# Loading W2 of the last four experts, and small tables, at another point of a two-layer kernel's DMA queue

## The chip, the cores and the metric

The kernel runs on one core of a Trainium2 chip. The metric is the device time of one execution in microseconds. The kernel before has a median of 1398.03 us over three runs (1396.85, 1399.25, 1398.03).

## The reference

Two layers, each an attention block and an expert block with residuals, on x of shape (2, 2048, 256) in f32. The first layer has linear attention and a capacity-based mixture of 8 experts. The second layer, whose end the change touches, is this (cut):

```python
x = x + ga * _L1_attn_ref(h, ...)          # causal linear attention, q/k/v by two-layer MLPs, layer norm
h = _layernorm(x, axis=-1) * (1 + cb) + sb
x = x + gb * _L1_ffn_ref(h, ...)

def _L1_ffn_ref(x, centroids, gamma, beta, W1, b1, W2, b2):
    def _sublayer(xs, g, b, W1e, b1e, W2e, b2e):
        mu = jnp.mean(xs, axis=-1, keepdims=True)
        var = jnp.mean(jnp.square(xs - mu), axis=-1, keepdims=True)
        h = (xs - mu) * jax.lax.rsqrt(var + EPS) * g + b
        return xs + jax.nn.relu(h @ W1e.T + b1e) @ W2e.T + b2e
    feats = x.reshape(-1, x.shape[-1])
    scores = jax.lax.stop_gradient(feats @ centroids.T)
    expert = jnp.argmax(scores, axis=1)
    onehot = jax.nn.one_hot(expert, E, dtype=feats.dtype)
    alpha = jax.nn.sigmoid(jnp.sum(feats * centroids[expert], axis=-1, keepdims=True))
    ys = jax.vmap(_sublayer, in_axes=(None, 0, 0, 0, 0, 0, 0))(feats, gamma, beta, W1, b1, W2, b2)
    y = jnp.einsum('te,etd->td', onehot, ys)
    out = alpha * y + (1.0 - alpha) * feats
```

Each of the 4096 tokens goes to the one expert with the best score. There are 8 experts with W1 of 256 x 1024 and W2 of 1024 x 256, 1 MB each.

## The kernel before

**Second attention.** The tokens are worked in 8 groups of 512 (G = 8, 4 tiles of 128 each). On every engine the helper steps() runs step(0) and step(1), four steps in a loop, step(6), step(7), and step(8). Step g projects group g+1, computes scores and state of group g, normalises its output into X, and finishes the features of group g-1: normalised (feat_n), multiplied with the centroids (logits), and stored to feat_dram. SyncE's part is store_step(g): store_base(g) stores the residual of group g-1 from X to the output, and then the features of group g-1 go to feat_dram once ScalarE's tanh of the best score is in. ao_ready counts TensorE's last matmul (L2088) of each tile's attention output, logit_made counts VectorE's copies of the logits (L1475), feat_stored and base_stored count landed stores.

**Routing tables.** After the last group VectorE, ScalarE and TensorE turn the chosen experts into a list of 39 blocks of 128 slots, each block with one expert: expert_of (L1584) is the block's expert, slot_from (L1594) and slot_to (L1597) are the token numbers to gather and to scatter.

**Expert stage.** For each of the 39 blocks GpSimd gathers 128 feature rows (L701, four blocks ahead), TensorE turns them (L2117), VectorE scales them with gamma and beta (L1618), TensorE multiplies with W1 (L2127, 32 matmuls), ScalarE applies the relu (L919), TensorE multiplies with W2 (L2150, 16 matmuls), VectorE adds o_b2 and gates (L1633 to L1641), and GpSimd adds the rows to the output (L707). W1 of a block's expert is loaded by SyncE per block (L525, w1_now, four places). W2 of all eight experts lies in one tile, e_w2, [128, 8, 8, 256], and TensorE waits for all eight (ew2_in) once, between the first layer and the second of block 0.

**Memory.** e_w2 shares its place with tiles of the second attention. The first four experts (EARLY = 4) have a place of their own (w2_early) and are loaded at the start of the attention (L494). Behind them lie xa, aT, midT, score, aqT, akT and others: expert 4 covers xa and aT (aT also holds the turned features for the logits, featT), experts 5 to 7 cover midT, score, aqT and akT, which the attention output needs last. In the kernel before these four are loaded after all stores of the attention have landed (L519). The tables gamma_col, beta_col and b1_cols lie in no shared place; o_b2 shares its place with groups 0 and 1 of X. VectorE waits for all four (l1_small) once, ahead of block 0. The profile calls w1_now w_now, e_w2 e_w, and o_b2 o_b.

Of the kernel before, what the change touches and what calls it, by code (L numbers as in the profile page):

```python
# [13 lines left out]
def program(nc, d, out):  # L14
# [5 lines left out]
    P = 128  # L20
    B, N, C = 2, 2048, 256
    T = B * N // P
    TB = T // B
    GT = 4
    G = T // GT
# [5 lines left out]
    E, F = 8, 1024  # L31
# [17 lines left out]
    with ctx:  # L49
        def sb(name, shape, dt=f32, on=ctx):  # L50
            return on.enter_context(nc.sbuf_tensor(name, shape, dt))

        def sem(name):
            return ctx.enter_context(nc.semaphore(name))
# [9 lines left out]
        o_b2 = sb("o_b2", [P, E, C], on=l1f)  # L64
# [29 lines left out]
        gamma_col, beta_col = sb("gamma_col", [P, K, E]), sb("beta_col", [P, K, E])  # L94
        b1_cols = sb("b1_cols", [P, E, M])
# [119 lines left out]
        EARLY = 4  # L215
# [25 lines left out]
        e_w2 = sb("e_w2", [P, E, M, C])  # L241
# [55 lines left out]
        sc_ready, sc_made, kvs_ready, state_made, ao_ready = sem("sc_ready"), sem("sc_made"), sem("kvs_ready"), sem("state_made"), sem("ao_ready")  # L297
        lnb_added, ln_scaled, fg_step = sem("lnb_added"), sem("ln_scaled"), sem("fg_step")
        fT_ready, fT_made, rl_ready, logit_made = sem("fT_ready"), sem("fT_made"), sem("rl_ready"), sem("logit_made")
        feat_stored, base_stored = sem("feat_stored"), sem("base_stored")  # L300
        ew2_in, l1_small = sem("ew2_in"), sem("l1_small")
# [35 lines left out]
        def steps(eng, step):  # L337

            step(0)  # L340
            step(1)
            with eng.Fori(0, 2) as i:
                for u in range(2):
                    step(2 * i + 2 + u, u)
            for g in range(6, G):
                step(g)
            return step(G)

        def norms(g):

            at = isinstance(g, int)
            if at and g == 0:
                return None, NL0 + 2, None, NL0 + 3
            if at and g > G - 3:
                n = NL0 + 4 * (G - 2) + 3 * (g - (G - 2))
                return n, None, n + 1, n + 2
            n = NL0 + 4 * g
            return n, n + 1, n + 2, n + 3
# [18 lines left out]
        def _(sp):  # L378
# [117 lines left out]
            def store_base(g):  # L496
                sp.wait_ge(fg_step, 2 * g)
                sp.dma_start(out_v[:, bass.ds((g - 1) * GT, GT)], X[:, bass.ds((g - 1) * GT, GT)]).then_inc(base_stored, 16)

            def store_step(g, u=None):  # L500
                if isinstance(g, int) and g == 0:
                    return
                if not (isinstance(g, int) and g == G):
                    store_base(g)
                sp.wait_ge(xn_made, GT * (norms(g)[2] + 1))
                sp.wait_ge(tanh_made, g)
                sp.dma_start(feat_v[:, bass.ds((g - 1) * GT, GT)], feat_n[:]).then_inc(feat_stored, 16)

            steps(sp, store_step)
            sp.wait_ge(feat_stored, 16 * G)  # L510
            sp.wait_ge(base_stored, 16 * (G - 1))

            sp.dma_start(gamma_col[:], d['gamma']).then_inc(l1_small, 16)
            sp.dma_start(beta_col[:], d['beta']).then_inc(l1_small, 16)
            sp.dma_start(b1_cols[:], d['b1_1']).then_inc(l1_small, 16)
            sp.dma_start(o_b2[:], d['L1_ffn_b2'].rearrange("(a e) c -> a e c", a=1).to_broadcast([P, E, C])).then_inc(l1_small, 16)
            sp.wait_ge(logit_made, G)
            for e in range(EARLY, E):
                sp.dma_start(e_w2[:, e], d['ew2'][:, e]).then_inc(ew2_in, 16)  # L519
            sp.wait_ge(s_step, SLOTS1)  # L520
            def load_block(n, a, i):
                if not (isinstance(n, int) and n < OB):
# [1669 lines left out]
```

## Time and profile before

| | us |
|---|---|
| median of three runs | 1398.03 |
| profiled execution | 1399.16 |
| its span | 1397.4 |
| TensorE busy | 1280.8 (92%) |
| VectorE busy | 840.5 (60%) |
| ScalarE busy | 597.3 (43%) |
| GpSimd busy | 401.4 (29%) |
| mean granted TensorE clock | 0.953 |

The profile is one execution. A time of an instruction is its start from the start of the span. Busy times say how much an engine worked, not what the end waited for; the chain of work that ended last says that. A landing is the time from the issue of a transfer to its completion. DMA share is the mean busy share of the core's 16 DMA engines, and PEclk is the granted clock of TensorE, 1.00 for 2.4 GHz and 0.50 for 1.2 GHz.

### The profile page before, as it was taken

The numbers are of one execution on the slowest core, as the hardware profiler recorded it, in microseconds if no ns is written. First come the engines' busy times: TensorE is split into PE (matmuls) and PEld (weight loads), VectorE is DVE, ScalarE is ACT, GpSimd is POOL, SyncE is SP. The second block draws the span as 40 slices with busy tenths as digits, with TensorE's granted clock in tenths as the row PEclk, the third lists the DMA queues.
The fourth block names the chain that finished last, engine by engine and source line by source line (L and its number), as shares of the span: only waits on it lengthen the run. The fifth ranks groups of instructions, "written<-read, shape, count | busy, mean of one in ns | idle before, by whom it ended". The sixth has DMA issues, their size and how long they took to land.

```text
span 1397.4 us, 23976 instructions
## 1 busy us (share of the span) xinstructions
PE 1280.8 (92%) x7884; PEld 1066.2 (76%) x7885; DVE 840.5 (60%) x2524; ACT 597.3 (43%) x1366; POOL 401.4 (29%) x322
## 2 busy tenths in 40 slices
PE   7989889878999999999998999999972599999996
PEld 4557545668999999999995566666662599999995
DVE  5467377885887767666555277778668333333332
ACT  3332223236777877777862332222211233322331
POOL 1000000012655655655643011111001133333332
PEclk9999899987999999999999999999995699999998
DMA  7001300024445544544654100000002866566650
GB/s 252 0 0 61 124 1 1 29 84 134 129 103 135 130 104 134 133 120 111 169 116 132 64 18 28 31 31 30 31 16 85 327 186 179 167 178 184 186 155 7
DMA packets 84211, 143.42 MB, mean 103 GB/s; under 512 B 13648, under 2 KB 69568, under 8 KB 77984
## 3 DMA queue, kind: packets, MB, share of 16 engines
q1 hardware_dynamic: 63328, 115.95, 24.0%
q0 software_dynamic: 20800, 26.44, 10.7%
q8 instruction: 43, 0.70, 0.2%
q14 instruction: 40, 0.33, 0.1%
HBM read 112.79 MB, written 30.49 MB: 103 GB/s over the span
## 4 chain that ended last, share of the span: by engine, by line
PE 70%; issue 23%; DVE 3%; ACT 2%; DMA 1%; POOL 1%; POOLq 0%; DVEq 0%; SPq 0%; ACTq 0%
PE bank L1932 13%; PE bank L1879 13%; PE bank L2127 10%; PE bank L2150 10%; PE bank L1988 6%; PE bank L2082 2%; PE bank L1997 2%; PE bank L2004 2%; PE bank L1992 2%; PE bank L2086 2%; PE bank L1862 1%; PE bank L1870 1%; PE bank L2048 1%; PE bank L2088 1%; PE bank L2058 1%
## 5 line engine op out<-in xcount | busy, mean ns | idle before, releaser
L586 POOL TENSOR_TENSOR rstd<-var_eps,half 128x4 f32<-128x4 f32 x48 | 57.2, 1191 | 563.2 <-DVE var_eps L1011 563.2
L649 POOL DMA_INDIRECT acc_dram<-y_out,put_tok x80 | 141.0, 1762 | 167.0 <-DVE y_out L1315 155.1
L1358 DVE TENSOR_TENSOR hid_lo<-hid,hid_hi 128x258 fp32r<-128x258 f32 (+1 forms) x256 | 109.3, 427 | 130.7 <-ACT hid L837 128.7
L919 ACT ACTIVATE o_midT<-bank,o_b 128x128 f32<-128x128 f32 x312 | 85.2, 382 | 206.2 <-DVE o_b L1610 189.4
L833 ACT ACTIVATE hid_hi<-bank,b_now 128x258 fp32r<-128x258 f32 (+1 forms) x256 | 123.3, 482 | 91.5 <-PE bank L1932 88.3
L1932 PE MATMUL bank<-pT_hi,w_hi 128*128 128x256 f32 (+1 forms) x512 | 150.9, 295 | 4.2 <-DVE pT_lo L1287 2.3
L2127 PE MATMUL bank<-oT,w_now 128*128 128x128 f32 x1248 | 147.6, 277 | 0.0
L1879 PE MATMUL bank<-hid_hi,w_hi 128*128 128x256 f32 (+1 forms) x512 | 147.6, 288 | 0.0
L1932 PE MATMUL bank<-pT_hi,w_lo 128*128 128x256 f32 (+1 forms) x512 | 146.2, 286 | 0.0
L1932 PE MATMUL bank<-pT_lo,w_hi 128*128 128x256 f32 (+1 forms) x512 | 145.8, 285 | 0.0
L1879 PE MATMUL bank<-hid_lo,w_hi 128*128 128x256 f32 (+1 forms) x512 | 144.9, 283 | 0.0
L1879 PE MATMUL bank<-hid_hi,w_lo 128*128 128x256 f32 (+1 forms) x512 | 144.8, 283 | 0.0
L2127 PEld LDWEIGHTS bank<-oT,w_now 128*128 128x128 f32 x1248 | 144.5, 194 | 0.1
L2150 PE MATMUL bank<-e_w,o_midT 128*128 x624 | 141.0, 379 | 0.0
L2150 PEld LDWEIGHTS bank<-e_w,o_midT 128*128 128x128 f32 x624 | 115.7, 190 | 14.1
L837 ACT ACTIVATE hid<-bank,b_now 128x258 f32<-128x258 f32 (+1 forms) x256 | 122.5, 479 | 0.0
L707 POOL DMA_INDIRECT y_dram<-o_out,slot_to x39 | 61.9, 1587 | 180.7 <-DVE o_out L1641 175.3
L639 POOL DMA_INDIRECT picked<-norm_dram,pick_tok x80 | 97.3, 1216 | 37.9 <-issue 23.5
L1932 PEld LDWEIGHTS bank<-pT_hi,w_hi 128*128 128x128 f32 x512 | 98.3, 192 | 5.2 <-DVE pT_lo L1287 2.4
L1932 PEld LDWEIGHTS bank<-pT_lo,w_hi 128*128 128x128 f32 x512 | 98.4, 192 | 0.0
L1932 PEld LDWEIGHTS bank<-pT_hi,w_lo 128*128 128x128 f32 x512 | 98.0, 191 | 0.0
L1879 PEld LDWEIGHTS bank<-hid_hi,w_hi 128*128 128x128 f32 x512 | 97.0, 190 | 0.2
(288 smaller groups left out, 2528.8 us busy)
## 6 DMA issues: line engine op xcount, KB each, us to landing
w_now<-ew_in SPq DMA_DIRECT2D x39, 1024.0 KB, 6.1
w_raw<-L_ffn_w_in SPq DMA_DIRECT2D x32, 1024.0 KB, 5.2
e_w<-ew_in SPq DMA_DIRECT2D x8, 1024.0 KB, 10.7
feat_dram<-feat_n SPq DMA_DIRECT2D x8, 514.0 KB, 3.3
norm_dram<-xn SPq DMA_DIRECT2D x8, 512.0 KB, 3.0
acc_dram<-X SPq DMA_DIRECT2D x8, 512.0 KB, 4.1
y_dram<-X SPq DMA_DIRECT2D x8, 512.0 KB, 2.9
X<-L_attn_x_in SPq DMA_DIRECT2D x1, 2048.0 KB, 17.9
```

What stands on the lines that cost most here:

```text
L639: nc.gpsimd.indirect_dma_start(out=picked[0:n, q % 2, j], out_offset=None, in_=norm_dram[q // (RUNS // B)], in_offset=rows_at(pick_tok, q, ...
L649: nc.gpsimd.indirect_dma_start(out=acc_dram, out_offset=rows_at(put_tok, q, j), in_=y_out[0:n, q % 2, j], in_offset=None, bounds_check=B * ...
L707: nc.gpsimd.indirect_dma_start(out=out, out_offset=bass.IndirectOffsetOnAxis(ap=slot_to[:, n:n + 1], axis=0), in_=o_out[:, n % 2], in_offs ...
L833: nc.scalar.activation(hid_hi[:, m, 0:n], bank[2 + m % 3][:, 0:n], ACT.Gelu, bias=b_now[:, v, m:m + 1]).then_inc(hid_hi_made, 1)
L837: nc.scalar.activation(hid[:, m % 4, 0:n], bank[2 + m % 3][:, 0:n], ACT.Gelu, bias=b_now[:, v, m:m + 1]).then_inc(hid_made, 1)
L919: nc.scalar.activation(o_midT[:, u, m], bank[1 + m // 2][:, (m % 2) * P:(m % 2 + 1) * P], ACT.Relu, bias=o_b1[:, u, m:m + 1]).then_inc(o_m ...
L1358: nc.vector.tensor_tensor(hid_lo[:, m, 0:n], hid[:, m % 4, 0:n], hid_hi[:, m, 0:n].bitcast(f32), ALU.subtract).then_inc(hid_lo_made, 1)
L1879: last = nc.tensor.matmul(bank[6 + c][:, 0:n], w[:, v, 1, at_c], h[:, m, 0:n], start=m == 0 and a == 0, stop=m == M - 1 and a == 2)
L1932: here = nc.tensor.matmul(bank[2 + m % 3][:, 0:n], w[:, v, 0, k * F + m * P:k * F + (m + 1) * P], p[:, r, k, 0:n], start=k == 0 and a == 0 ...
L1988: last = nc.tensor.matmul(bank[2 + i % 2][:], a_w1[:, a, k, m * P:(m + 1) * P], aT[:, k], start=k == 0, stop=k == K - 1)
L2127: last = nc.tensor.matmul(bank[1 + m // 2][:, (m % 2) * P:(m % 2 + 1) * P], w1_now[:, a, k, m * P:(m + 1) * P], oT1[:, u, k], start=k == 0 ...
L2150: last = nc.tensor.matmul(bank[5 + u][:, 0:C], o_midT[:, u, m], e_w2[:, bass.ds(e, 1), m].rearrange("p e c -> p (e c)"), start=m == 0, sto ...
```

## The change

The loads of W2 for experts 4 to 7 move into SyncE's last store step. Experts 5, 6 and 7 are issued when ao_ready has its last count, and expert 4 when logit_made has its last count; both stand ahead of the store of the last feature group. The loads of gamma, beta and b1 move ahead of the store steps. The load of o_b2 now comes right after the store steps, ahead of the two waits for landed stores. The waits that stood ahead of the W2 loads (all stores landed, logit_made) are still there for the W1 loads of the expert stage, except that of logit_made, which now stands inside the last store step.

```diff
@@ -497,26 +497,32 @@
+            def late_w2(experts):
+                for e in experts:
+                    sp.dma_start(e_w2[:, e], d['ew2'][:, e]).then_inc(ew2_in, 16)
+
             def store_step(g, u=None):
                 if isinstance(g, int) and g == 0:
                     return
+                if isinstance(g, int) and g == G:
+                    sp.wait_ge(ao_ready, GT * G)
+                    late_w2(range(EARLY + 1, E))
+                    sp.wait_ge(logit_made, G)
+                    late_w2(range(EARLY, EARLY + 1))
                 if not (isinstance(g, int) and g == G):
                     store_base(g)
                 sp.wait_ge(xn_made, GT * (norms(g)[2] + 1))
                 sp.wait_ge(tanh_made, g)
                 sp.dma_start(feat_v[:, bass.ds((g - 1) * GT, GT)], feat_n[:]).then_inc(feat_stored, 16)
 
-            steps(sp, store_step)
-            sp.wait_ge(feat_stored, 16 * G)
-            sp.wait_ge(base_stored, 16 * (G - 1))
-
             sp.dma_start(gamma_col[:], d['gamma']).then_inc(l1_small, 16)
             sp.dma_start(beta_col[:], d['beta']).then_inc(l1_small, 16)
             sp.dma_start(b1_cols[:], d['b1_1']).then_inc(l1_small, 16)
+            steps(sp, store_step)
             sp.dma_start(o_b2[:], d['L1_ffn_b2'].rearrange("(a e) c -> a e c", a=1).to_broadcast([P, E, C])).then_inc(l1_small, 16)
-            sp.wait_ge(logit_made, G)
-            for e in range(EARLY, E):
-                sp.dma_start(e_w2[:, e], d['ew2'][:, e]).then_inc(ew2_in, 16)
+            sp.wait_ge(feat_stored, 16 * G)
+            sp.wait_ge(base_stored, 16 * (G - 1))
+
             sp.wait_ge(s_step, SLOTS1)
```

## Rows read from the trace of the kernel before

**Rows 1.** Page, part 4: the chain that ended last, by engine.

```profile
PE 70%; issue 23%; DVE 3%; ACT 2%; DMA 1%; POOL 1%; POOLq 0%; DVEq 0%; SPq 0%; ACTq 0%
```

**Rows 2.** The same chain in order of time, 1090 to 1111: start, length, what.

```profile
1090.43 0.21 DVE slot_to L1597
...
1091.23 7.17 DMA o_in<-feat_dram,slot_from
...
1100.25 0.24 DVE oT L1618
1100.62 0.66 PE bank L2117 x2
1101.28 5.40 PE bank L2127 x32
...
1106.90 3.57 PE bank L2127 x32
1110.47 3.46 PE bank L2150 x16
```

**Rows 3.** Issues, KB, us to landing: W2 from 1078.7; issued 1083.8, 1093.0, 1073.5.

```profile
DMA to landing us min/median/max: 6.9/9.9/12.7
...
w_now<-ew_in SPq DMA_DIRECT2D x1, 1024.0 KB, 11.6
...
o_in<-feat_dram,slot_from POOLq DMA_INDIRECT x1, 6.4
...
feat_dram<-feat_n SPq DMA_DIRECT2D x1, 514.0 KB, 3.4
```

**Rows 4.** Stretches: us, busy (x) by engine, PEclk, DMA share, GB/s.

```profile
1065.00:1070.00 5.00, 2.91 (x13) 2.52 (x13) 3.66 (x16) 1.19 (x2) 1.01 (x1) 0.50 0.00 0
...
1089.00:1091.00 2.00, 0.16 (x5) 0.04 (x2) 1.60 (x8) 0.00 (x0) 0.00 (x0) 0.50 1.04 438
...
1104.00:1105.00 1.00, 1.00 (x7) 1.00 (x6) 0.00 (x0) 0.27 (x2) 0.00 (x0) 0.50 1.10 459
1105.00:1106.00 1.00, 1.00 (x11) 1.00 (x11) 0.00 (x0) 0.53 (x3) 0.00 (x0) 1.00 0.74 291
```

**Rows 5.** Landings of 1350 to 1358, last gather (1357.87) last; and all gathers' issues.

```profile
w_now<-ew_in SPq DMA_DIRECT2D x1, 1024.0 KB, 4.8
...
o_in<-feat_dram,slot_from POOLq DMA_INDIRECT x1, 4.9
...
o_in<-feat_dram,slot_from POOLq DMA_INDIRECT x1, 3.6
...
L701 POOL DMA_INDIRECT o_in<-feat_dram,slot_from x39: 944/987/1482, 1091.2 to 1357.9; - x39
```

**Rows 6.** Timeline of SyncE's issues: start, us from first to last, line.

```profile
756.95 3.62 SPq L494 DMA_DIRECT2D e_w<-ew_in  x4
823.54 0.40 SPq L498 DMA_DIRECT2D y_dram<-X  x1
...
1060.32 13.53 SPq L507 DMA_DIRECT2D feat_dram<-feat_n  x2
...
1078.71 2.05 SPq L519 DMA_DIRECT2D e_w<-ew_in  x4
1083.82 1.48 SPq L525 DMA_DIRECT2D w_now<-ew_in  x2
1093.05 0.41 SPq L498 DMA_DIRECT2D y_dram<-X  x1
```

**Rows 7.** Timeline of the engines at the end of the attention.

```profile
1049.26 0.70 PE L2088 MATMUL bank<-av_tok,score 128*128 128x256 f32 x2 [0.94 <-DVE score L1499]
...
1069.80 1.38 DVE L1020 TENSOR_SCALAR feat_n<-feat,mean,rstd 128x256 f32<-128x256 f32 x4 [1.19 <-POOL rstd L586]
...
1072.74 0.19 DVE L1475 COPY logit<-bank 128x32 f32<-128x32 f32 x1 [1.56 <-PE bank L2048]
```

**Rows 8.** Line L1447 in all steps: ns min/median/max, first and last start.

```profile
L1447 DVE TENSOR_TENSOR a_out<-feat,row x8: 1218/1222/1226, 821.0 to 1090.5; 128x1024 f32<-128x1024 f32 x8
```

## Prediction

> **What bounds the kernel now.** I read the chain that ended last first. Most of it is TensorE [rows 1], so a change to DMA issue can only pay where the chain leaves TensorE. Then I read the same chain in order of time around the place where the four moved loads are issued [rows 2]. There the reader is to see one foreign piece: after the routing tables are finished (slot_to, 1090.43), GpSimd issues the gather of block 0 at 1091.23 and everything waits 7.17 us for its rows. After that come two turns with a VectorE step between them (L2117, L1618, L2117), and from 1101.28 TensorE is not released by anything else: 3.57 and 3.46 us and a short turn for each block, 39 blocks, to the end. Whatever makes block 0 start earlier moves this whole stage, since nothing in it waits.
>
> Next the landings [rows 3] and the transfer share [rows 4]. The four W2 loads of 1 MB are issued from 1078.7 on and land up to 12.7 us later, so the last is in at about 1080.3 + 12.7 = 1093.0. The first W1 load behind them, issued at 1083.8, takes 11.6 us and is in at 1095.4; the second is in about 2.4 us later (1 MB at the 438 GB/s of [rows 4] is 2.39 us), near 1098. So when the gather is issued the 16 DMA engines have some 7 us of work in hand, about 3 MB. TensorE's wait for W2 itself costs nothing: it stands after block 0's first layer, which ends at 1106.7, and W2 is in at 1093.0.
>
> What would a gather cost without that work? Late in the stage there is a gather with the last W1 load beside it, 4.9 us, and one issued when no load is in flight, 3.6 us [rows 5]. The gathers of blocks 0 and 1 took 7.17 [rows 2] and 6.4 [rows 3].
>
> **The change part by part.**
>
> W2 of experts 5 to 7 is now issued in the last store step, after ao_ready has its last count. SyncE gets to that wait only when it has issued the feature store at 1060.32 [rows 6]; the last attention matmul L2088 had started at 1049.26 and took 0.70 [rows 7], so the wait is met. Three issues follow at about 1060.8 to 1062.3. The DMA engines do nothing between 1065 and 1070 [rows 4] and three loads need 3 x 2.4 = 7.2 us, so they are in by about 1071. In the queue they stand behind the feature store of 1060.32. VectorE must see that store complete before it writes feat_n again at 1069.80 [rows 7]; a store of this size takes 3.4 us [rows 3], so it is in at 1063.7, with 6.1 us to spare. Cost: nothing.
>
> W2 of expert 4 waits for the last logits copy, which ends at 1072.93 [rows 7], and is issued at about 1073.0. Queued behind that wait on SyncE is only the last feature store. Its two issues before and now are at 1060.32 and at 1060.32 + 13.53 - 0.38 = 1073.47 [rows 6]; ahead of the second there is now one more issue of about 0.45 us, begun at the same time, so it shifts by 0.1 at most. Its data stand behind 1 MB: 3.4 + 2.4 us, landed near 1079.4. Waiting for it are SyncE (until the expert table is ready, and its next issue is at 1083.82 [rows 6]) and GpSimd's first gather at 1091.23 [rows 2]. Both come later by 4 us or more. Cost: nothing. The 1 MB of o_b2 goes behind it and is in near 1082, before the W1 load of 1083.82, so at 1083.8 the queue is empty.
>
> The three small tables go ahead of the store steps: 3 issues of about 0.45 us, directly behind the early W2 loads (4 issues, 756.95 to 760.57), and the next issue on SyncE is at 823.54 because it waits for VectorE [rows 6]. 62.97 us of waiting hide 1.4 us of issue. If that cover were gone they would cost 1.4 us once. GpSimd's queue is passed by nothing: no instruction of its own is moved.
>
> Does the traffic slow the engines? The end of the attention now runs beside full-rate loads. The same VectorE operation of 128x1024 took 1218 to 1226 ns in all eight places [rows 8], the last of them at 1090.5 beside a full DMA share [rows 4]. I take zero.
>
> Now the sum at block 0. The two W1 loads start alone at 1083.82. A lone one takes 4.8 us [rows 5]: in at 1088.6, the second at 1091.0. They are no longer late for anything; what is late next is the gather again. The first gather is issued at 1091.23 as before and meets an almost empty set of engines. From 3.6 us [rows 5] and 0.5 us for its longer issue (the longest of the 39 occupied GpSimd for 1.48 us and I take it for this one, the median is 0.99 [rows 5]) I get 4.1 us, landed at 1095.3 instead of 1098.4: 3.1 us. From there to the second turn is 1100.62 - 1098.4 = 2.2 us (turn, gate, modulation), so the second turn is ready at 1097.5. It also needs the second gather, issued at 1093.02. The base store of 0.5 MB is issued at 1093.05 [rows 6] and W1 of block 2 follows, so this one is not alone: bounds are 3.6 and 6.4 us, landed between 1096.6 and 1099.4. Nearest is the gather with one load beside it, 4.9 us (1097.9), but at its first half only the smaller store is in flight, so I take 4.5 us: 1097.5, just when the modulation is ready. The second turn is at 1097.5 instead of 1100.62. **Gain 3.1 us.** Bounds of the sum: 6.4 us for the second gather gives 1.2 us; both at 3.6 us (first landed at 1094.8, next step at 1097.0) gives 3.6; below 3.6 for both reaches 4.5.
>
> TensorE's clock: at 1104 it is granted 0.50, at 1105 it is 1.00 [rows 4], which is why block 0's first layer took 5.40 us where the next took 3.57 [rows 2]. I move this stretch as it stands. The rise may fall otherwise against the matmuls; each microsecond more at the low level costs 0.5 us, so I allow 1 us either way.
>
> What a rule of the Trainium skill would make of it. In "DMA: Bandwidth & Descriptors", section "Anatomy of one DMA — SWDGE (gpsimd) path", a GpSimd-issued DMA is put at about 2.0 us plus its bytes at 436 GB/s; for the 0.13 MB of a gather that is 2.3 us, an estimate by that page, and it would put the gain above 4.5 us. The one gather that I found beside no load took 3.6 us [rows 5], so I sum with the row. Against the change speaks the section "Queues, rings and completion order": a completion count lands only after every earlier write of that DMA engine, whatever queue it came from. By that, the second gather also waits for what the base store has in front of it; the loaded 6.4 us of [rows 3] fit it. It is the second rival below.
>
> **From the sum to the time.** Profiled execution 1399.16 with a span of 1397.4, so 1.8 us lie around it. Span after: 1397.4 - 3.1 = 1394.3, that execution 1396.1. The median of the three runs lies 1.1 below the profiled one (1398.03), so I predict 1398.03 - 3.1 = **1394.9 us**.
>
> **The rivals.**
>
> 1. *A larger gain.* Both gathers faster than the row at 3.6 us, and the clock rise falls well: 3.6 to 4.9 us, some 1393.7. For it: 3.6 us was measured beside a running scatter, which the first gather doesn't have. Against: the DVE operations of 1.22 us and the longer issue stay. Chance 0.13.
>
> 2. *The second gather takes the place of the first.* The base store and the W1 load behind it keep it at 5.5 to 6.4 us: turn at 1098.5 to 1099.4, gain 1.2 to 2.1, 1396.4. For it: gathers beside one W1 load take 4.9 us or more. Against: the 3 MB in front are gone. Chance 0.19.
>
> 3. *The gather's time isn't the load.* If 6 to 7 us are its own cost at this place, or if the loads are not issued before 1073 and so aren't earlier in effect (the change doesn't do what it says), the gain is 0 to 0.6: 1397.7. Against: 3.6 us in [rows 5] and the idle engines of [rows 4]. Chance 0.08.
>
> 4. *The burst holds back the feature store of 1060.32.* If it is only reported complete with the three loads behind it (1060.7 + 3.4 + 7.2 = 1071.3), VectorE's feat_n (1.38 us) ends at 1072.7 instead of 1071.2, still ahead of the logits copy at 1072.74 [rows 7]. It would have to land after 1074.4 to give the 3.1 us back. It stands within the forecast.
>
> 5. *Slower.* TensorE starts block 0 earlier but stays at 0.50 longer. In 1065 to 1070 it worked 2.91 of 5.00 us without being granted more [rows 4]. If the turns and the first layer, fed in pieces, leave it at the low level for all of blocks 0 and 1, first layer and second are doubled: 3.46 + 2 x 3.57 = 10.6 us of matmuls more at half speed, 10.6 more time, less the 3.1, so up to 1402. It decides from 6.2 us more at the low level on (0.5 x 6.2 = 3.1). Against: the first layer is 32 matmuls without a gap, as before. Chance of ending slower by over 0.2%: 0.04.
>
> **How the numbers follow.** Forecast, a gain of 2.1 to 3.6 us: 0.56. The rivals 1, 2, 3 and 5 hold 0.13, 0.19, 0.08 and 0.04. A measurement of this kernel can tell about 0.2%, 2.8 us, from no change (the three runs before lie 2.4 us apart), and the forecast lies right above that bound, so it splits: faster by over 0.2% gets 0.35 of the 0.56, all of rival 1 and a little of rival 2 by scatter between runs, 0.50; slower 0.05; the rest, 0.45, is within 0.2%. The range takes rivals 1 and 2 in and the scatter of the runs: 1392.9 to 1397.6; it leaves out rivals 3 and 5 and the far end of 1.
>
> **What would show it.** Four W2 issues at about 1060.8 to 1062.3 and 1073.0; a DMA share near 1 between 1062 and 1070; nothing queued at 1091.2; W1 of block 0 landing in 4.8 us instead of 11.6; the first gather in 4.1 instead of 7.17; the first layer of block 0 from about 1098.2; the later blocks as long as before. It is wrong if the first gather still takes 6 us, if the second turn waits for the second gather beyond 1098.5, if slot_to comes later than 1090.4, or if the first layer of block 0 takes more than 6.4 us.

## The result, and the profile after

The changed kernel takes 1395.37 us (median of 16 runs, 1393.49 to 1396.75) beside 1398.89 for the kernel before (16 runs in the same comparison, 1396.33 to 1401.98). The ratio is 0.9977 with a 95% interval of 0.9969 to 0.9984. That is 2.2 to 4.3 us of gain; the two medians lie 3.5 apart. The forecast was 1394.9, from a gain of 3.1 and a kernel before at 1398.03, the median of its first three runs.

The profiled span is 1393.4 us, 4.0 less than before. Not all of this is the change: slot_to starts at 1089.63 instead of 1090.43, so 0.8 us lies in the stages ahead. It is scatter: in a second profile of the same changed kernel slot_to starts at 1090.91, and over all kernels below between 1088.14 and 1090.91. I therefore count everything from slot_to on. The chain after, in order of time (start, length, what), answers to [rows 2]:

```profile
1089.63 0.21 DVE slot_to L1603
...
1090.43 1.48 POOL o_in L707
...
1092.22 4.92 DMA o_in<-feat_dram,slot_from
...
1097.19 0.69 PE bank L2123 x2
1097.88 4.84 PE bank L2133 x32
...
1102.93 3.57 PE bank L2133 x32
1106.50 3.46 PE bank L2156 x16
```

The 7.17 us of the first gather are gone from the chain. What stands there is the second gather, issued at 1092.22. From slot_to to the second turn it is 7.56 us, before it was 1100.62 - 1090.43 = 10.19. From slot_to to block 0's second layer it is 16.87 us, before 20.04. From there on every block takes what it took: 286.9 us from block 0's second layer to the end of the span, before (1397.4 - 1110.47) and after (1393.4 - 1106.50).

SyncE's issues after (start, us from first to last) answer to [rows 6]:

```profile
754.01 3.61 SPq L494 DMA_DIRECT2D e_w<-ew_in  x4
757.66 0.43 SPq L518 DMA_DIRECT2D gamma_col<-gamma_in  x1
...
758.61 0.43 SPq L520 DMA_DIRECT2D b_cols<-b_in  x1
821.43 0.40 SPq L498 DMA_DIRECT2D y_dram<-X  x1
...
1059.95 12.54 SPq L502 DMA_DIRECT2D e_w<-ew_in  x4
1072.67 0.40 SPq L516 DMA_DIRECT2D feat_dram<-feat_n  x1
1073.11 0.51 SPq L522 DMA_DIRECT2D o_b<-L_ffn_b_in  x1
1083.10 1.49 SPq L531 DMA_DIRECT2D w_now<-ew_in  x2
1092.25 0.41 SPq L498 DMA_DIRECT2D y_dram<-X  x1
```

The stretches (us, busy and count by engine, PEclk, DMA share, GB/s) answer to [rows 4]: the transfers are now where the engines were idle, and behind the issue of the first gather, at 1090.43, there is next to nothing.

```profile
1060.00:1065.00 5.00, 0.00 (x0) 0.00 (x0) 4.86 (x19) 0.00 (x0) 1.18 (x1) 0.50 0.92 287
1065.00:1070.00 5.00, 3.71 (x17) 3.32 (x17) 3.66 (x17) 1.19 (x2) 1.01 (x1) 0.50 1.00 419
...
1091.00:1092.00 1.00, 0.00 (x0) 0.00 (x0) 1.00 (x1) 0.00 (x0) 0.91 (x1) 0.50 0.02 8
```

Landings after, to [rows 3] (KB, us): the W1 load of block 0 (11.6 before), the second gather (6.4 before) and the last feature store (3.4 before). The last line is the first turn, from the timeline.

```profile
w_now<-ew_in SPq DMA_DIRECT2D x1, 1024.0 KB, 4.5
...
o_in<-feat_dram,slot_from POOLq DMA_INDIRECT x1, 4.9
...
feat_dram<-feat_n SPq DMA_DIRECT2D x1, 514.0 KB, 7.5
...
1093.88 0.66 PE L2123 MATMUL bank<-ident,o_in 128*128 128x128 f32 x2 [5.52 <-DMA o_in<-feat_dram,slot_from]
```

### The profile page after: what moved, and what is told of

It reads as the page before. It is cut to its first block, busy times and chain, and to the rows that moved or that the text cites. A ratio compares the mean times of both kernels' runs of the same rounds, so it can differ in the third digit from the quotient of the medians.

```text
span 1393.4 us, 23976 instructions
## 1 busy us (share of the span) xinstructions
PE 1280.0 (92%) x7884; PEld 1064.6 (76%) x7885; DVE 840.6 (60%) x2524; ACT 597.0 (43%) x1366; POOL 401.5 (29%) x322
## 4 chain that ended last, share of the span: by engine, by line
PE 70%; issue 23%; DVE 3%; ACT 2%; POOL 1%; DMA 1%; POOLq 0%; DVEq 0%; SPq 0%; ACTq 0%
PE bank L1938 13%; PE bank L1885 13%; PE bank L2133 10%; PE bank L2156 10%; PE bank L1994 6%; PE bank L2088 2%; PE bank L2003 2%; PE bank L2010 2%; PE bank L2092 2%; PE bank L1998 2%; PE bank L1868 1%; PE bank L1876 1%; PE bank L2054 1%; PE bank L2094 1%; PE bank L2064 1%
```

## The experiments

All kernels are read by the same four numbers, in us, each from one profiled execution: first turn, second turn and start of block 0's second layer, counted from the start of slot_to, and the length of block 0's first layer. The ratio is the device time over that of the kernel before on the same chip, from 6 to 16 runs of each changed kernel. Two kernels have one run each, and a single run tells no difference of this size.

| kernel | first turn | second turn | first layer | second layer | ratio (95%) |
|---|---|---|---|---|---|
| before | 8.11 | 10.19 | 5.40 | 20.04 | |
| changed | 4.25 | 7.56 | 4.84 | 16.87 | 0.9977 (0.9969 to 0.9984) |
| changed, again | 4.33 | 7.66 | 4.82 | 16.96 | 0.9980 (0.9970 to 0.9991) |
| tables alone | 5.26 | 8.63 | 5.98 | 19.09 | 0.9978 (0.9970 to 0.9987) |
| W2 alone | 4.24 | 7.80 | 4.73 | 17.00 | 0.9981 (0.9972 to 0.9989) |
| five extra loads | 7.39 | 9.47 | 5.75 | 19.67 | 1.0003 (0.9994 to 1.0011) |
| all W2 late | 8.74 | 10.82 | 5.55 | 20.82 | 0.9999 (0.9990 to 1.0008) |
| both held | 4.20 | 6.28 | 6.08 | 16.82 | 0.9975 (0.9966 to 0.9985) |
| W1 alone held | 4.24 | 6.41 | 5.39 | 16.28 | one run, 1393.11 us |
| store behind W1 | 4.24 | 6.33 | 5.43 | 16.24 | one run, 1394.15 us |
| 20 extra matmuls | 5.82 | 7.47 | 3.57 | 15.24 | 0.9972 (0.9962 to 0.9982) |
| held, 20 extra | 5.87 | 7.52 | 3.57 | 15.29 | 0.9964 (0.9950 to 0.9977) |
| held, 15 extra | 4.73 | 6.38 | 3.57 | 14.15 | 0.9971 (0.9959 to 0.9983) |

### The two parts of the change, each alone

Tables alone: the block in store_step is taken out, and the four W2 loads stand behind the waits for the stores again.

```diff
-                if isinstance(g, int) and g == G:
-                    sp.wait_ge(ao_ready, GT * G)
-                    late_w2(range(EARLY + 1, E))
-                    sp.wait_ge(logit_made, G)
-                    late_w2(range(EARLY, EARLY + 1))
...
             sp.wait_ge(base_stored, 16 * (G - 1))
+            sp.wait_ge(logit_made, G)
+            late_w2(range(EARLY, E))
```

> Only the small tables and o_b2 are moved; W2 of experts 4 to 7 is again loaded after all stores of the attention. Counted is the way from slot_to to the second turn of the expert stage (L2117 before, 10.19 us; 7.56 us in the changed kernel). Theory A (the gathers wait behind transfers that are still queued, whoever asked for them): 1 MB and some 1.8 us of issue are gone from the queue ahead of W2, so six loads from about 1078 are done near 1092.4 and both gathers are nearly free: first gather 3.5 to 4.5 us, way to the second turn 7.6 to 8.5 us, so 1.5 to 2.5 us faster than before by the tables alone. Theory B (it is W2 alone that counts, the tables are decoration): way 10.2 us as before, no gain.

W2 alone: the four table loads stand behind the waits again.

```diff
+            steps(sp, store_step)
+            sp.wait_ge(feat_stored, 16 * G)
+            sp.wait_ge(base_stored, 16 * (G - 1))
+
             sp.dma_start(gamma_col[:], d['gamma']).then_inc(l1_small, 16)
...
-            steps(sp, store_step)
             sp.dma_start(o_b2[:], d['L1_ffn_b2'].rearrange("(a e) c -> a e c", a=1).to_broadcast([P, E, C])).then_inc(l1_small, 16)
-            sp.wait_ge(feat_stored, 16 * G)
-            sp.wait_ge(base_stored, 16 * (G - 1))
-
```

> Only W2 of experts 4 to 7 is moved; the small tables and o_b2 are loaded after the stores have landed, as before. Theories A and B: o_b2 is 1 MB issued near 1080 and done by 1083.5, when the first W1 load is issued; way from slot_to to the second turn 7.6 us, whole gain of 3 to 4 us kept. Rival C (the small tables had to leave the place ahead of the W1 loads): W1 is issued later by up to 1.5 us, which block 0 doesn't feel, so also the whole gain; C and A part only if the way is longer than 8.5 us.

Tables alone (three small tables and the 1 MB of o_b2) already bring 1.56 of the 2.63 us that the whole change brings up to the second turn. The W2 loads are issued at 1076.49, and the last of them takes 10.9 us and is in at 1089.0, before the first gather is issued at 1089.65. What is still in flight then are the two W1 loads, and the engines stay full until 1092. SyncE's issue of W2 and its landings, a stretch behind the gather's issue, and the chain:

```profile
1076.49 1.93 SPq L502 DMA_DIRECT2D e_w<-ew_in  x4
DMA to landing us min/median/max: 4.5/7.9/10.9
...
1090.00:1091.00 1.00, 0.00 (x0) 0.00 (x0) 0.97 (x2) 0.00 (x0) 1.00 (x1) 0.50 1.01 426
...
1088.85 0.21 DVE slot_to L1600
...
1091.44 5.99 DMA o_in<-feat_dram,slot_from
...
1098.17 5.98 PE bank L2130 x32
```

The first turn comes 5.26 us after slot_to, where it was 8.11. The second gather takes 5.99 us, and the second turn, at 8.63, comes just outside the 7.6 to 8.5 that theory A gave. Theory B falls: it is not W2 as such. W2 alone keeps nearly the whole way (7.80 beside 7.56 and 7.66), so the tables add little to it; they and W2 are two ways to the same thing, less in the queue at the gather. Its time, 0.9981, is a gain of 1.5 to 3.9 us, where 3 to 4 was expected.

By the device time the three can't be told apart: tables alone gain as much (0.9978) as the whole change (0.9977 and 0.9980). The second turn's gain of tables alone, 1.56 us, would be a ratio of 0.9989. That difference isn't explained. The profiled execution was the slowest of this kernel's 11 (1396.60, median 1394.71), and its first layer of 5.98 us is the second longest of all, so its way may not be that of the median run.

### Putting the queue back

```diff
             sp.wait_ge(base_stored, 16 * (G - 1))
 
+            sp.wait_ge(ew2_in, 16 * E)
+            late_w2(range(EARLY - 1, E))
...
-            pe.wait_ge(ew2_in, 16 * E)
+            pe.wait_ge(ew2_in, 16 * (E + 5))
```

> The changed kernel, and W2 of experts 3 to 7 is loaded a second time into the same place at the point where the kernel before loaded W2 (five extra loads, 5 MB; TensorE waits for all of them at the same wait). It puts the queue back without moving anything else. Theory A: seven loads from about 1080 to 1097, first gather again 6.5 to 7.5 us, way to the second turn 9.5 to 10.5 us, time as before the change (gain 0 to 0.8 us). Rival D (the gain lay in the earlier stages, 0.8 us of the span is gained ahead of slot_to, or in the scatter of runs): the gain of about 3 us stays.

```profile
1089.82 0.21 DVE slot_to L1605
...
1090.62 6.45 DMA o_in<-feat_dram,slot_from
...
1099.29 0.66 PE bank L2125 x2
```

A stretch of the same kernel when the gather is issued:

```profile
1091.00:1092.00 1.00, 0.00 (x0) 0.00 (x0) 0.97 (x2) 0.00 (x0) 1.00 (x1) 0.50 1.03 434
```

Five loads that nobody needs, put into the old place, bring the first gather back into the chain (6.45 us) and take the whole gain away: 1.0003. First gather and second turn (9.47) lie 0.05 and 0.03 us under the 6.5 and 9.5 that were expected at least. So the cause is what is in the queue, not the stages ahead and not the scatter (rival D).

### All of W2 at once, when the last part of the memory is free

```diff
                 if isinstance(g, int) and g == G:
-                    sp.wait_ge(ao_ready, GT * G)
-                    late_w2(range(EARLY + 1, E))
                     sp.wait_ge(logit_made, G)
-                    late_w2(range(EARLY, EARLY + 1))
+                    late_w2(range(EARLY, E))
```

> The changed kernel, but all four W2 loads wait for the last logits copy and are issued at about 1072, ahead of the last feature store and o_b2; nothing is loaded at 1060. Theory A (only what is still queued when the gathers are issued counts): 4 MB, 0.5 MB and 1 MB from about 1073.5 are done near 1087, the two W1 loads by 1092, first gather 3.5 to 4.5 us, way from slot_to to the second turn 7.5 to 8.6 us, like the kernel with the tables alone (8.63); gain of the change kept but for up to 1 us. Theory G (it takes the early start at 1060, during the last group): way 10 us, no gain. The last feature store now stands behind 4 MB and lands near 1086, still ahead of the gather; W1 of block 0 is issued only then, near 1086.5, and lands near 1093, still ahead of the second turn.

```profile
1087.46 1.48 SPq L529 DMA_DIRECT2D w_now<-ew_in  x2
...
1088.33 0.21 DVE slot_to L1601
1089.12 7.80 DMA o_in<-feat_dram,slot_from
...
1099.15 0.66 PE bank L2121 x2
```

```profile
1089.00:1090.00 1.00, 0.00 (x0) 0.00 (x0) 0.97 (x2) 0.00 (x0) 0.88 (x1) 0.50 0.99 385
```

This expectation missed, and it teaches the most. W2 is out of the way in time. But the last feature store now stands behind 4 MB and lands 13.5 us after its issue at 1072.96, SyncE waits for its landing before it may issue W1, and W1 of blocks 0 and 1 is issued at 1087.46, 0.87 us before slot_to. The gathers meet those 2 MB instead of W2: first gather 7.80 us, second turn at 10.82, no gain (0.9999). I had seen the later issue of W1 and only asked whether W1 would be in time, not what would be beside it. The number is theory G's, the mechanism is theory A's: what is in flight when the gather is issued. The loads at 1060, in the idle stretch, keep 3 of the 4 MB out of that store's way. They are one way to the gain and not the only one, as tables alone show.

### What holds the second gather

Both held: SyncE waits for it to land before the base store and W1 of blocks 2 and 3. W1 alone held: the wait stands behind the store. Store behind W1: the order is turned round, without a wait for the gather. The first block below shows the line for each of the first two kernels; a kernel has only the one that its comment names.

```diff
             for a in range(2):
                 load_block(a, a, 0)
+            sp.wait_ge(gathered[1], F0_ROWS[1] + 16)      # both held
             store_base(G)
+            sp.wait_ge(gathered[1], F0_ROWS[1] + 16)      # W1 alone held
             for a in range(2, OB):
                 load_block(a, a, 0)
```

```diff
-            store_base(G)
+            sp.wait_ge(fg_step, 2 * G)                    # store behind W1
             for a in range(2, OB):
                 load_block(a, a, 0)
+            store_base(G)
```

> The changed kernel, and SyncE waits until the gather of block 1 has landed before it issues the base store of the last group and the W1 loads of blocks 2 and 3. Theory A: the second gather, 4.9 us in the changed kernel, falls to 3.3 to 3.7 us, since nothing is in flight beside it; then the second turn waits for VectorE's modulation of block 0, way from slot_to 6.3 to 6.6 us instead of 7.56, 1.0 to 1.3 us faster than the changed kernel. W1 of blocks 2 and 3 is issued 2 to 3 us later and is still in time. Rival E (a gather of block 1 takes its 4.9 us from standing behind the first on GpSimd's queue, not from the other transfers): way stays at 7.5 us, time unchanged.

> The changed kernel, and SyncE issues the base store of the last group as before, then waits until the gather of block 1 has landed, then issues W1 of blocks 2 and 3. The second gather has the 0.5 MB store beside it and no load. Theory S (the store issued just behind it is what holds the second gather): the gather stays at 4.5 to 5 us, way from slot_to to the second turn 7.2 to 7.6 us. Theory L (the 1 MB loads hold it): 3 to 3.8 us, way 6.3 to 6.6 us as in the kernel that holds both.

> The changed kernel with the two swapped: after the same wait on VectorE, W1 of blocks 2 and 3 is issued first and the base store behind them, with no further wait. The second gather has 2 MB of loads beside it. Theory S: the store comes to the engines only after the loads, so the gather falls below 4.5 us. Theory L: 5.5 to 6.5 us, as beside full queues in the kernel before (6.4), way from slot_to to the second turn 8.3 to 9.3 us.

Both held, landing of the second gather, a stretch, and the chain:

```profile
o_in<-feat_dram,slot_from POOLq DMA_INDIRECT x1, 2.8
...
1090.00:1091.00 1.00, 0.00 (x0) 0.00 (x0) 0.90 (x1) 0.00 (x0) 0.69 (x2) 0.50 0.00 0
...
1089.11 3.26 DMA o_in<-feat_dram,slot_from
...
1094.59 0.66 PE bank L2124 x2
1095.25 6.08 PE bank L2134 x32
```

W1 alone held, chain:

```profile
1090.73 3.77 DMA o_in<-feat_dram,slot_from
```

Store behind W1, chain:

```profile
1091.84 3.70 DMA o_in<-feat_dram,slot_from
```

With no store or load beside it the second gather takes 2.8 us, less than the 3.3 to 3.7 that were expected, and the second turn comes at 6.28; rival E falls. With the store alone beside it 3.8 us, with W1 loads alone beside it 3.7 (the first is issued at 1092.58, 0.74 after the gather), and with both 4.9 to 5.2 in the three profiles where the queue was empty before; in tables alone, where it wasn't, 6.0. So theories S and L are both wrong as they were put: the store costs 1.0 us, the loads 0.9, the two in a row 2.1 and more. Removing either brings the second turn to within 0.13 us of the 6.28 of the kernel that holds both, where VectorE's modulation is the last to come.

Yet the kernel that holds both is no faster than the changed one in device time (0.9975 beside 0.9977 and 0.9980). Its profile shows one way in which 1.28 us can be lost again: the first layer took 6.08 us instead of 4.84, and block 0's second layer starts at 16.82 after slot_to instead of 16.87. In the two kernels with one run each it starts at 16.28 and 16.24, so there half of the 1.2 us is left.

### The low clock at block 0

The first layer of block 0 took 4.73 to 6.08 us over the ten profiles without extra matmuls, mean 5.40, and 3.57 is the same work at the high level. The ten are not spread evenly. Where the second turn came 2.1 to 2.2 us after the first, the layer took 5.39 to 6.08 us (six profiles, the kernel before among them). Where TensorE waited longer between the turns, 3.3 to 3.6 us, it took 4.73 to 4.84 in three profiles (the changed kernel twice, W2 alone) and 5.98 in the fourth (tables alone). So an earlier second turn can mean a longer first layer; with one profile for most kernels this is not shown to be the cause. The extra work goes ahead of the first turn:

```diff
             pe.wait_ge(s_step, SLOTS1)
+            for _ in range(20):
+                nc.tensor.matmul(bank[7][:, 0:P], ident[:], ident[:], start=True, stop=True)
             turn1(0, 0, 0, 0)
```

> The changed kernel, and TensorE does 20 extra matmuls (128x128 of the identity, into a bank that nobody reads) between the routing tables and the first turn, 4.4 us of work at the low clock, within the 5.5 us in which it waited for the gather. The extra results are thrown away. Theory H (what is left at block 0 is the low clock): the rise comes before or early in the first layer, which takes 3.57 to 4.0 us instead of 4.84 and the 5.40 of before; way from slot_to to the second layer of block 0 15.3 to 15.9 us instead of 16.87; about 1 to 1.5 us faster than the changed kernel. Rival F (the clock falls back in the 3 us between the two turns, or the extra work delays the first turn): first layer 4.7 us or more, no gain or up to 0.5 us slower.

> Both: SyncE holds the base store and W1 of blocks 2 and 3 until the gather of block 1 has landed, and TensorE does the 20 extra matmuls whose results are thrown away. Theories A and H together: way from slot_to to the second turn 6.3 us, first layer near 3.6 us, second layer of block 0 at 14.0 to 14.6 us after slot_to instead of 16.87 in the changed kernel; 2.3 to 2.9 us faster than it, near 1392.5 us beside 1397.5 before. If the clock falls at the same time of the chip whatever TensorE did, first layer 5 to 6 us as in the holding kernel (6.08) and nothing more than that.

> The kernel that holds the base store and the W1 loads of blocks 2 and 3 until the gather of block 1 has landed, with 15 extra matmuls instead of 20 (results thrown away). An extra matmul took 0.36 us, not 0.22, so that 20 of them ran 7.2 us and pushed the first turn from 4.2 to 5.8 us after slot_to; 15 are 5.4 us and end with the landing. Theory H: first turn again 4.2 to 4.4 us after slot_to, second turn at 6.1 to 6.4, first layer 3.57 to 4.2, second layer of block 0 at 13.8 to 14.6 us after slot_to (15.1 with 20 of them in this kernel): 1392.0 beside 1397.5 before, some 2.5 us faster than the changed kernel. If the rise of the clock falls after the extra work, first layer 4.5 us or more and second layer of block 0 above 14.8.

The line of the extra matmuls (ns min/median/max, two instructions for each), the chain, and three stretches of the kernel with 20:

```profile
L2141 PE MATMUL bank<-ident x40: 274/421/560, 1086.7 to 1093.7; 128*128 128x128 f32 x40
...
1086.90 7.10 PE bank L2141 x40
1093.99 0.23 PE bank L2123 x2
...
1095.64 0.41 PE bank L2123 x2
1096.05 3.57 PE bank L2133 x32
...
1091.00:1092.00 1.00, 1.00 (x7) 1.00 (x7) 0.00 (x0) 0.00 (x0) 0.72 (x1) 0.50 0.57 156
1092.00:1093.00 1.00, 1.00 (x10) 1.00 (x10) 0.00 (x0) 0.00 (x0) 0.95 (x1) 0.95 1.01 316
...
1094.00:1095.00 1.00, 0.21 (x2) 0.00 (x0) 0.46 (x2) 0.00 (x0) 0.22 (x1) 1.00 1.00 345
```

The rise from 0.50 to 1.00 now falls into the extra work, the clock stays up over the pause between the turns, and the first layer takes 3.57 us: theory H. My size of the extra work was wrong. I counted a matmul at 0.22 us at the low clock, but that is what two instructions take at the high level (3.57 / 16 in the first layer). The 20 took 7.1 us, 0.36 each on average over both levels, ran into the time of the first turn (5.82 instead of 4.25) and made the second gather's delay invisible. The kernel with 20 and nothing held reached block 0's second layer at 15.24, near the 15.3 to 15.9 that were expected, but for that same reason the one that holds both missed two of its marks: second turn at 7.52 instead of 6.3, second layer at 15.29 instead of 14.0 to 14.6. Its time, 1392.48, met the 1392.5 that was expected, but not by that way. With 15 and both transfers held (chain):

```profile
1094.73 0.23 PE bank L2124 x2
...
1096.38 0.41 PE bank L2124 x2
1096.79 3.57 PE bank L2134 x32
...
1104.15 3.46 PE bank L2159 x16
```

The start of the second layer is 14.15 us after slot_to, within what was expected and 2.7 less than in the changed kernel. The first turn, at 4.73, missed its 4.2 to 4.4, since 15 extra matmuls took 6.0 us and not 5.4. The times are 1393.38 (6 runs, ratio 0.9971), where 1392.0 was expected, and, for 20 in the kernel that holds both, 1392.48 (7 runs, 0.9964); they do not tell the three kernels with extra matmuls apart. All three medians, 1392.48 to 1393.38, lie under the changed kernel's 1394.76 to 1395.37, but the intervals of the ratios overlap. So the shorter first layer is shown, and the 2.7 us of the profiles are not shown in device time: on the same chip the medians lie 1.4 apart (1393.38 and 1394.76). The changed kernel on the chip of the last comparison:

> The changed kernel again, on the same chip as the two above, so that they are compared with it directly. Way from slot_to to the second turn 7.3 to 7.9 us; ratio to the kernel before 0.9970 to 0.9985. The first layer of block 0 takes anything from 4.7 to 6.1 us, as in the looks so far, whatever the gathers do.

## Why the prediction was right, and where it was off

The mechanism was right, and the time is in part luck: two terms of the sum were off in opposite ways. The second turn gained 2.6 us and not 3.1, and a first layer shorter by 0.56 us, which the forecast had not put in, filled the gap.

**The bound.** Right. Nothing waits in the expert stage after block 0's first layer, and the gain at its start arrives at the end.

**The queue at the gather.** Right, and shown: taking the transfers away gives the gain, five useless loads take it back, and the tables alone bring 1.56 of 2.63 us at the second turn. I did not see how much the tables do by themselves: with them alone W2 is in before the gather is issued, and in device time that kernel is as fast as the changed one.

**First gather.** Forecast 4.1 us to land; the turn behind it starts 1093.88 - 1090.43 = 3.45 us after the issue. I added 0.5 us for the longer issue to a row of 3.6 that was itself not alone. In the kernel that holds both, the first gather took 3.26 us and the second 2.8, with no store or load beside either. So the 0.5 was the right size and the 3.6 was 0.8 too long. On this the Trainium skill, "DMA: Bandwidth & Descriptors", section "Anatomy of one DMA — SWDGE (gpsimd) path", was nearer than my row: for a gather its formula gives an estimate of 2.3 us, 0.5 under the 2.8. This error cost nothing in the sum, as the second turn waited for the second gather: where that one is held free, the second turn comes at 6.28 us, and here it came at 7.56.

**Second gather.** The term that was mis-sized the other way: 4.5 forecast, 4.92 measured. So the second turn came at 7.56 after slot_to, where the forecast had 1097.5 - 1090.43 = 7.1, and the gain up to it is 2.6 us, not 3.1. The second rival is thereby half true: the second gather did take the place of the first, but with 4.9 us and not 5.5 or more.

**The clock.** I moved the first layer of 5.40 us as it stood; it took 4.84 in this profile. These 0.56 us bring the profiled gain from 2.6 to 3.17 at the second layer. They were inside the allowance, which had no direction. Whether they belong to the change is open: the changed kernel's second profile has 4.82, while over all ten profiles the length scatters by 1.35 us. The slower rival didn't come about; its worst case was also added up wrongly, for 10.6 us more on 1394.9 would be 1405.5 and not 1402.

**The moved issues.** W2 at 1059.95 and 1072.16 (1060.8 and 1073.0 forecast, less the 0.8 of the span), and the last feature store is issued 0.54 us after the logits copy ends, as before. It lands after 7.5 us, at 1080.2, forecast 1079.4. I wrote that those who wait for it come later by 4 us or more; SyncE issued W1 2.9 us after it landed. That cover was thinner than I said, and the kernel with all of W2 late shows the price when it is gone: the whole gain. The small tables were free (62.4 us of waiting behind them), and VectorE did its last feature steps beside a DMA share of 1.00 in the same time as before (1.38 us for feat_n). The feature store ahead of the three loads, issued at 1059.52, landed after 4.2 us, 5.3 us before VectorE wrote feat_n again, so rival 4 had no effect.

**The signs.** One of the signs of being wrong was a bad one: slot_to later than 1090.4. It came at 1089.63 here and at 1090.91 in the second profile of the same kernel, so it tells scatter and not the change.

## What to carry to other kernels

Ask of every late load what it will be beside, not only whether it arrives in time: here 1 MB loads that nobody waited for cost about 3 us, since a small gather on the chain was issued while they were in flight. When a load is moved ahead of a store, ask how much later that store may land. Here 7.5 us instead of 3.4 cost nothing, and 13.5 us brought the same collision back one step later, since the W1 loads are issued behind that landing. And where a wait is shortened in front of TensorE, read the clock that it starts with: part of the gain can stay there.

## What the runs showed of the hardware

- A gather of 128 rows took 2.8 to 3.3 us from issue to landing with no store or load beside it, 3.7 to 3.8 beside a store or loads, 4.9 to 6.0 beside a store and loads, and 6.4 to 7.8 while the DMA engines were full all the time.
- An f32 matmul of 128x128 is two instructions here. In a row of them 15 took 6.0 us and 20 took 7.1, with the rise of the clock inside both rows; at the high level two instructions take 0.22 us.
- TensorE's first dense work after the pause took 4.73 to 6.08 us in ten profiles, for what takes 3.57 at the high level.
